# Output projection and second feed-forward product of a four-layer encoder: batches inside the weight units, weight splits ahead of the norms

## What was changed

In the output projection the loop over the two batches moves inside the loop over the two units: the order of the four blocks (unit half u, batch b) was (0,0) (1,0) (0,1) (1,1) and becomes (0,0) (0,1) (1,0) (1,1). Each block waits for its own quarter of the attention result. The transposes of the first batch's norm, which stood before the last three matmuls, now stand behind all of them. In the second feed-forward product the last four blocks become (2,0) (2,1) (3,0) (3,1). The splits of unit 11 are put ahead of the first norm on ScalarE and VectorE, and so are those of unit 19 ahead of the second pair of norms; unit 20 now stands behind both norms on both engines. No instruction is added or removed.

```diff
--- before.py
+++ after.py
@@ -889,8 +889,8 @@
             act.activation(m.hT_hi[:, :, b * P:(b + 1) * P], by_block(m.bank[H1T_BANKS[b]]), ACT.Copy).then_inc(
                 m.h1T_hi, 1)
 
+        unit(11)
         ln_root(act, m, i * 2 + 3, 0)
-        unit(11)
         normed_hi(0)
         unit(12)
         ln_root(act, m, i * 2 + 3, 1)
@@ -911,10 +911,10 @@
             if p in FF2_UNIT_AT:
                 unit(U_FF2 + FF2_UNIT_AT.index(p))
         unit(18)
+        unit(19)
         ln_root(act, m, i * 2 + 4, 0)
-        unit(19)
+        ln_root(act, m, i * 2 + 4, 1)
         unit(20)
-        ln_root(act, m, i * 2 + 4, 1)
 
 
 def dve_layers(dve, m, step):
@@ -1032,12 +1032,11 @@
 
         dve.wait_ge(m.rows_in, i * 16 + 16)
         dve.wait_ge(m.h_ready, (i + 1) * B)
+        unit(11)
         for b in range(B):
             dve.wait_ge(m.wo_mm, i * B + b + 1)
             own.done(dve.tensor_tensor(m.s_tok[:, b, :], m.bank[WO_BANKS[b]][:], m.h_tok[:, b, :], ALU.add))
             layer_norm(m.s_tok, b, i * 2 + 3, ROW_G1, ROW_B1, m.h1_ready)
-            if b == 0:
-                unit(11)
             dve.wait_ge(m.h1T_hi, i * B + b + 1)
             dve.tensor_tensor(m.hT_lo[:, :, b * P:(b + 1) * P], by_block(m.bank[H1T_BANKS[b]]),
                               m.hT_hi[:, :, b * P:(b + 1) * P].bitcast(F32), ALU.subtract).then_inc(m.h1T_lo, 1)
@@ -1057,11 +1056,12 @@
             if p in FF2_UNIT_AT:
                 unit(U_FF2 + FF2_UNIT_AT.index(p))
         unit(18)
+        unit(19)
         for b in range(B):
             dve.wait_ge(m.ff2_mm, i * B + b + 1)
             own.done(dve.tensor_tensor(m.s_tok[:, b, :], m.bank[FF2_BANKS[b]][:], m.rows[:, ROW_BF, :], ALU.add))
             layer_norm(m.h_tok, b, i * 2 + 4, ROW_G2, ROW_B2, m.h_ready)
-            unit(19 + b)
+        unit(20)
         assert own.n == own.per, own.n
     dve.wait_ge(m.h_ready, (L + 1) * B)
     for b in range(B):
@@ -1204,14 +1204,11 @@
                           m.ident[:]).then_inc(m.h1T_mm, 1)
 
 
-        for b in range(B):
-            for u in range(2):
-                w_hi, w_lo = unit(U_WO + u)
-                if u == 0:
-                    pe.wait_ge(m.vT_lo_done, i * 4 + 2 * b + 2)
+        for u in range(2):
+            w_hi, w_lo = unit(U_WO + u)
+            for b in range(B):
+                pe.wait_ge(m.vT_lo_done, i * 4 + 2 * b + u + 1)
                 for k in range(KT):
-                    if (b, u, k) == (1, 1, KT - 1):
-                        normed_by_feature(0)
                     last = three_passes(pe, m.bank[WO_BANKS[b]][:], m.vT_hi[:, KT * u + k, b * P:(b + 1) * P],
                                         m.vT_lo[:, KT * u + k, b * P:(b + 1) * P], w_hi[:, k, :], w_lo[:, k, :],
                                         u == 0 and k == 0, u == 1 and k == KT - 1)
@@ -1219,6 +1216,7 @@
                     last.then_inc(m.wo_mm, 1)
                 elif b == B - 1:
                     last.then_inc(m.wo_half, 1)
+        normed_by_feature(0)
 
         def hidden_by_token(n):
             u, b = FF1_TOK_ORDER[n]
@@ -1265,7 +1263,7 @@
         hidden_by_feature(7)
         pe.wait_ge(m.relu_done, i * FF1_OUTS + max(hidden_place(f) for f in range(FF1_TOK)))
 
-        for u, b in ((0, 0), (0, 1), (1, 0), (1, 1), (2, 0), (3, 0), (2, 1), (3, 1)):
+        for u, b in ((0, 0), (0, 1), (1, 0), (1, 1), (2, 0), (2, 1), (3, 0), (3, 1)):
             w_hi, w_lo = unit(U_FF2 + u)
             pe.wait_ge(m.ff_lo_done, i * FF1_OUTS + max(hidden_place(2 * u), hidden_place(2 * u + 1)))
             for k in range(KT):
```

## The program it belongs to

```python
h = x                                  # [2, 128, 512], here the layer norm of the residual
for i in range(4):                     # 16 heads of 64, feed-forward width 2048
    ...                                # attention over 128 tokens gives vec [2, 128, 1024]
    h = layer_norm(h + vec @ W_o[i], ln1_g[i], ln1_b[i])
    ff = relu(h @ W_ff1[i] + b_ff1[i]) @ W_ff2[i] + b_ff2[i]
    h = layer_norm(ff, ln2_g[i], ln2_b[i])
```

## Baseline

| measure | value |
|---|---|
| median of 3 runs | 1240.96 us (1240.55 to 1243.2) |
| profiled execution, its own time | 1240.64 us |
| span of that execution's trace | 1238.8 us |
| TensorE matmuls busy | 1154.4 us (93%) |
| VectorE busy | 648.5 us (52%) |
| ScalarE busy | 535.2 us (43%) |
| chain of work that ended last | TensorE 80%, VectorE 10%, ScalarE 5%, issue 4% |
| one layer, 374.50 to 495.80 us | 121.30 us; TensorE busy 116.98, VectorE 97.08, ScalarE 76.96, granted clock 1.00 |

### Profiler output for the unedited kernel

The page is one execution under the profiler, slowest core; times in us unless marked ns, Lnnn a source line. Parts: engine busy times, 40 slices in busy tenths (PEclk is TensorE's granted clock), DMA queues, the critical chain, the costliest instruction groups (busy, mean ns, idle before and its releaser), DMA issues.

```text
span 1238.8 us, 19079 instructions
## 1 busy us (share of the span) xinstructions
PE 1154.4 (93%) x7356; PEld 807.4 (65%) x7357; DVE 648.5 (52%) x1150; ACT 535.2 (43%) x895; POOL 46.8 (4%) x14
## 2 busy tenths in 40 slices
PE   4999899999989999999999999995899999999998
PEld 4876687866769887978797889784443333334333
DVE  4307961059748878887888788877311111111111
ACT  4213672225858754864586458652111121111121
POOL 2210002200040000000000000000000000000000
PEclk9999999999999999999999999998699999999999
DMA  7000020000046235624652454347105409939995
GB/s 311 6 1 1 2 104 34 1 1 2 35 171 247 81 141 206 227 102 136 212 202 102 163 220 168 122 148 302 71 0 235 171 0 408 404 153 424 422 423 221
DMA packets 28664, 197.51 MB, mean 159 GB/s; under 512 B 3664, under 2 KB 4176, under 8 KB 4944
## 3 DMA queue, kind: packets, MB, share of 16 engines
q1 hardware_dynamic: 28624, 196.95, 41.0%
HBM read 196.42 MB, written 0.52 MB: 159 GB/s over the span
## 4 chain that ended last, share of the span: by engine, by line
PE 80%; DVE 10%; ACT 5%; issue 4%; DVEq 0%; DMA 0%; ACTq 0%
PE bank L1607 15%; PE bank L79 13%; PE bank L81 13%; PE bank L80 13%; PE bank L1626 8%; PE bank L583 5%; PE bank L608 3%; ACT w_hi L88 3%; PE bank L1575 2%; PE bank L1154 2%; DVE w_lo L97 2%; PE bank L631 2%; DVE s_own L514 2%; DVE raw L514 1%; PE bank L1179 1%
## 5 line engine op out<-in xcount | busy, mean ns | idle before, releaser
L97 DVE TENSOR_TENSOR w_lo<-raw,w_hi 128x2048 fp32r<-128x2048 f32 x74 | 170.6, 2306 | 32.7 <-ACT w_hi L88 32.5
L88 ACT ACTIVATE w_hi<-raw 128x2048 fp32r<-128x2048 f32 x78 | 148.9, 1919 | 41.1 <-PE bank L81 40.7
L1607 PE MATMUL bank<-piece,xg 128*64 128x512 f32 x520 | 142.4, 599 | 0.0
L79 PE MATMUL bank<-hT_hi,w_hi 128*128 128x256 f32 x384 | 109.3, 285 | 5.5 <-DVE hT_lo L937 5.5
L81 PE MATMUL bank<-hT_hi,w_lo 128*128 128x256 f32 x384 | 108.6, 283 | 0.0
L80 PE MATMUL bank<-hT_lo,w_hi 128*128 128x256 f32 x384 | 108.6, 283 | 0.0
L1626 PE MATMUL bank<-piece,hidden_T 128*64 128x512 f32 x416 | 95.0, 597 | 10.1 <-ACT hidden_T L1424 10.1
L1607 PE MATMUL bank<-raw,xg 128*64 128x512 f32 x312 | 97.5, 614 | 0.7 <-ACT xg L1412 0.7
L540 DVE COPY v_all<-bank 128x512 f32<-128x512 f32 x32 | 22.1, 692 | 126.3 <-PE bank L81 126.3
L1536 DVE TENSOR_TENSOR hidden<-bank,silu 128x512 f32<-128x512 f32 x26 | 18.0, 692 | 121.7 <-PE bank L1607 121.7
L1545 DVE TENSOR_TENSOR y_lo<-bank,y_hi 128x512 fp32r<-128x512 f32 x13 | 9.0, 692 | 136.0 <-ACT y_hi L1435 136.0
(11 more groups left out here) (238 smaller groups left out, 2381.5 us busy)
## 6 DMA issues: line engine op xcount, KB each, us to landing
raw<-w_stream SPq DMA_DIRECT2D x96, 1024.0 KB, 4.8
piece<-w_stream SPq DMA_DIRECT2D x72, 1024.0 KB, 10.1
raw<-ctx_t SPq DMA_DIRECT2D x8, 1024.0 KB, 7.0
rows<-layer_rows SPq DMA_DIRECT2D x4, 1280.0 KB, 6.6
raw<-w_cross SPq DMA_DIRECT2D x4, 1024.0 KB, 6.2
v_all<-mask SPq DMA_DIRECT2D x1, 1024.0 KB, 6.9
x_res<-x SPq DMA_DIRECT2D x1, 512.0 KB, 3.5
out<-x_res SPq DMA_DIRECT2D x1, 512.0 KB, 2.8
```

Of the source, the lines that this page charges most:

```text
L79: pe.matmul(out, w_hi, m_hi, start=first, stop=False)
L88: act.activation(dst[:].rearrange("p k n -> p (k n)"), m.raw[:, s % RING, :], ACT.Copy).then_inc(m.hi_done[s % RING], 1)
L97: eng.tensor_tensor(l_[:].rearrange("p k n -> p (k n)"), m.raw[:, s % RING, :], h[:].rearrange("p k n -> p (k n)").bitcast(F32), ALU.subtr ...
L1607: last = pe.matmul(m.bank[group][strip(s), :], m.xg[:, k, :], m.piece[2 * group + s][:, k, :], start=k == 0, stop=k == KT - 1, tile_positi ...
```

## Measured

| | before | after |
|---|---|---|
| median | 1242.08 us (4 runs, 1240.55 to 1243.49) | 1262.16 us (4 runs, 1261.21 to 1262.46) |
| span of the profiled execution | 1238.8 us | 1260.2 us |
| VectorE, ScalarE busy | 648.5, 535.2 us | 648.6, 533.8 us |
| TensorE busy | 1154.4 us | 1162.5 us |

What follows compares the result with a forecast made beforehand. TensorE bounds the layers but stands still at two seams for a chain of norm, transposes and splits on VectorE and ScalarE. Four layers at 2.7 + 1.4 us are 16.4 us, giving 1257 us, range 1250 to 1264.

Steps and rivals of the forecast that it cites:

- First seam: Output projection to first feed-forward product: both splits ahead start the norm 4.2 us later, next product 2.7 us later per layer.
- Second seam: Second feed-forward product to next layer: second norm starts at 489.6 instead of 488.40, unit 20's low split later; 1.4 us per layer.
- The term that failed is the clock: Longer pauses of TensorE could lower its clock; no size given, only widens the range upwards.
- nothing behind the seams gives the time back: Work after the two seams follows their later starts, with nothing seen in it to recover the time.
- The strongest way to the other side: Splits ahead hidden behind matmuls at both seams: removal saves 1.1 and 1.4 us, kernel 1231 us; chance of faster 0.03.

## Looking back

### Why the prediction was right, and which term it lacked

The prediction was 1257 us, 1250 to 1264; measured were 1262.16 us, slower by 20.1 us where 16.4 were forecast. Two seams matter here: the first lies between the output projection and the first feed-forward product, the second between the second feed-forward product and the next layer. At each of them TensorE waits for a norm, its transposes and the low part hT_lo.

The main cause of the outcome is the new order of the blocks. In the output projection, whose seam makes most of the loss, the first batch's bank is now complete 12 matmuls, or 2.6 us, later, while only 12 matmuls instead of 24 are left to cover its norm, and TensorE waits for the rest. With that order alone and the splits in their old places the kernel took 1265.18 us, ratio 1.0185 (1.0168 to 1.0203), no less than with the whole change (1262.16 us, 1.0161). The longer pause also brings TensorE's clock down to half, which makes 6.8 us of the loss.

First seam. The prediction said that the splits put ahead hold the first norm and that the next product starts 2.7 us later in each layer. Right. The norm was forecast for 435.4 and began at 435.56 in a trace that ran 0.25 us late; at full clock the stretch up to hT_lo grew by 2.56 us. The prediction did not say which part of the change does it. Most is the order (1.97 us with it alone); the splits ahead add 0.6. The norm's input was complete at 434.01, but VectorE was in the low split, which stands in front of the norm in its list, until 435.64. The Trainium skill ("TensorE: Matmul & The Clock Gate", section "Architectural detail: the array is 16× 32×32, not 1× 128×128") calls the queues of VectorE and ScalarE strictly first-in, first-out; the traces agree: with the splits moved and the old block order, VectorE stood idle for 5.05 us in front of the split, for most of this time with the input of the norm behind it complete.

Second seam. The prediction said that the second norm and the split behind it start later, 1.4 us in each layer. The mechanism was right and the size 0.2 too high: the stretch grew by 1.19 us. The forecast had the last split start at 493.6 us, after ScalarE's high split; with the later start of the place taken off (5.2 us) it started at 493.4. The high split and the second norm ended there within 0.1 us of each other, so the trace does not say which of the two held it. Here the two parts of the change work against each other: the order alone costs 2.0 us, and splits ahead take 0.8 back.

The two seams at full clock, 4 x (2.56 + 1.19), make 15.0 us, where the prediction had 16.4.

The term that failed is the clock. The prediction named it (longer pauses of TensorE could lower it) but used it only to widen the range and put 0 us into the sum. No price for it was worked out, so that the result still lies within the range, at 1262.16 of at most 1264 us, is in part luck. It measured 6.8 us: 6.4 in the first feed-forward matmuls (1.9, 1.6, 1.5 and 1.4 us in the four layers) and 0.4 in the first layer's transposes. When TensorE was kept busy in the pause with 18 matmuls that nothing reads, the clock stayed at 1.00, the stretch between the two hT_lo behind the projection fell back to its old 6.2 us, and the kernel took 1256.79 us although it had more to do. The two seams and the clock make 21.8 us in the layers; the spans differ by 21.4 and the medians by 20.1 us, as the profiled execution before was 1.4 us faster than its median.

That nothing behind the seams gives the time back held, but for 0.7 us: from the third block of the first feed-forward product to the start of the second product it took 19.8 us before (445.03 to 464.84) and after (450.20 to 470.02), and the mixture-of-experts block behind the layers took 0.7 us less.

The strongest way to the other side, splits hidden behind matmuls and 1231 us, did not come about. The splits of unit 11 took 4.3 us from their release (431.33 to 435.64), and the new order leaves 2.7 us until the norm's input is there. With the splits moved alone and the old order the kernel took 1283.14 us in one run: there the unit that the split overwrites comes free only after the first bank is complete (2.65 us after it in the kernel before), and TensorE waits 6.21 us in one go. Each part is thus bad alone, and the order hides much of what the splits cost.

### What to carry to other kernels

When a chain of small steps on other engines follows a product, finish one half of the result early: the order of blocks that completes both halves late saved nothing on the matmul engine here, and it took away the cover of the chain. Before moving a side job ahead of the chain, compare its time from release to end (here 4.3 us) with the time until the chain's input is there (2.7 us); an engine that works in order keeps the chain waiting for the difference, less what the side job held up at its old place (0.9 us here). And price a longer pause of TensorE twice, once as the pause and once as the half-speed matmuls behind it (here 10.2 us and 6.8 us at this seam).

### What the runs showed of the hardware

The clock fell after short pauses. Before, a wait of 1.75 us at the projection seam left the granted clock at 1.00 in all four layers. Two waits of 2.81 and 1.41 us with four transposes between them brought it to 0.50 in every layer: in the first layer at the end of the 2.81 us already, so that the transposes took 1.12 us, in the others only as the next product began, the transposes still taking 0.66 us. Two waits of 1.37 and 2.26 us, in the kernel with the block order alone, brought it down as well (0.57 on average from 441 to 445 us). At 0.50 the 512-column matmuls started 0.43 us apart instead of 0.23. With TensorE kept busy in the two waits of 2.81 and 1.41 us by matmuls that nothing reads, the granted clock stayed at 1.00 there in all four layers. The Trainium skill ("TensorE: Matmul & The Clock Gate", section "What's actually happening") says that "the default state is throttled, and activity releases the throttle"; the return to full clock at about 446.2 us, during the tenth matmul of the next product, agrees.

How much a given seam loses to it varies from layer to layer and from kernel to kernel although the pause is the same: 1.9 to 1.4 us within the changed kernel, and 1.6 to 2.0 us, with the transposes slow in all layers, in the kernel with the projection's part of the change alone. With the block order alone it is 1.6 us in three layers and 2.5 in the third. The clock can also fall behind the second seam: it did so once in each of three traces, at 1.5 us each (block order alone in the third layer; splits alone, 0.70 on average from 772 to 776 us, and TensorE kept busy at the first seam, both in the fourth), and in none of the other layers; why it was these is not known. So costs of the clock do not add up by seams: the projection's part alone lost 16.9 us of the medians and the whole change 20.1, although the second seam by itself measures 4.8 us.
